# Turning x3 by 32x32 blocks and a DRAM round trip, Prelu on the edges, and small loads apart

## The chip, the cores and the metric

One Trainium2 chip; the program runs on 8 of its cores, each on its own sixteenth of 128 graphs (16 graphs, in 8 pairs). The metric is device time in microseconds (us) of the slowest core. Engines: PE (matmul), DVE (VectorE), ACT (ScalarE), POOL (GpSimd) and SP (SyncE, which here only issues DMAs).

## The reference, cut to what matters

Four graph layers follow one another, each with a residual and a layer norm; x is 128 graphs of 128 nodes and 256 features in float32, adj 128x128 per graph.

```python
x = _layernorm(x + _L0_gnn_ref(x, adj, W), axis=-1)                        # x1
x = _layernorm(x + _L1_gnn_ref(x, adj, nodemask, Wqk, Wv), axis=-1)        # x2
x = _layernorm(x + _L2_gnn_ref(x, adj, W1, b1, gamma, beta, W2, b2), axis=-1)   # x3
x = _layernorm(x + _L3_gnn_ref(x, adj, Wv, bv, aw, ab, Wk, bk), axis=-1)   # out

def _L3_gnn_ref(X, A, Wv, bv, aw, ab, Wk, bk):          # X is x3
    Xw = X @ Wv + bv
    sj = Xw @ aw[:d, 0]; si = Xw @ aw[d:, 0]
    e = leaky_relu(sj[:, None, :] + si[:, :, None] + ab[0], negative_slope=0.2)
    alpha = A * exp(e)
    transition = alpha / (sum(alpha, axis=-1, keepdims=True) + 1e-12)
    for k in range(3):
        H = H + Xk @ Wk[k] + bk[k];  Xk = transition @ Xk
    return relu(H)
```

## The kernel before, in words

Each core works on 8 pairs of graphs. A pair's activations are tiles of 128 nodes x (2 graphs x 256 features), 128x512 in float32. A matmul contracts over partitions, so each layer first turns its input: features on partitions, nodes in the free dimension. Each float32 product is made as three products of parts (`three`, L719 to L723: hi x hi, lo x hi, hi x lo), so a turned tile is rounded to its hi part on ACT and the rest is made by a subtraction on DVE or POOL.

Nothing is scheduled at run time. Every engine has one straight program, written out as a table of tasks: PE_ORDER (L23), DVE_ORDER (L46), ACT_ORDER (L81), POOL_ORDER (L109) and SP_ORDER (L122). `convolve:2@1` means task convolve of pair 2, into PSUM bank 1. An engine works through its table in order, and each task waits on semaphores for the tasks that make its inputs and for those that read the buffer it overwrites. Further tables give each intermediate tile a buffer (unit). So a task that waits holds up all that stands behind it on its engine.

The tasks that matter here, for one pair. Layer 2 ends with convolve (PE), sum_x3, stats_x3, moments_x3 (DVE), root_x3 (POOL, the square root of the norm) and make_x3 (ACT, L1049). Layer 3 starts with flip_x3, four 128x128 transposes against the identity on PE (L741) into a PSUM bank; round_x3T on ACT (L1039) makes the hi part from the bank and split_x3T on DVE (L1237) the lo part. hop_two_a and hop_two_b, spread_scores (PE) follow; sum_edges (ACT, L1140) adds si and sj, leak_edges (DVE, L1384) is max(0.2 e, e), exp_edges (ACT) and weigh_edges (DVE, with adj_c, loaded on SP at L540) go on to the transition matrix, then flip_edges, hop_one, hop_zero and the output norm.

Small inputs come by load_rows (L567): vectors (15 KB), b1 (256 KB, one row broadcast to 128 partitions), b2 (128 KB, broadcast) and ab (0.5 KB, broadcast) are four DMAs that count on one semaphore. Its readers wait for all four (16 x 4): make_scores (PE, L767), weigh_w2 and bias_x2 (POOL) and mask_w (DVE). make_scores reads only vectors; b1 is read by scale_a and scale_b (DVE) in layer 2, b2 by bias_x2, ab by copy_scores.

Of the kernel before, what the change touches and what calls it, by code (L numbers as in the profile page):

```python
# [23 lines left out]
    neighbors:0@0 self:0@1 mixer:0@2 aggregate:0@3 mixer:1@4 neighbors:1@5 mixer:2@6 self:1@7 aggregate:1@0 neighbors:2@2  # L24
    mixer:3@4 self:2@3 aggregate:2@1 self:3@5 mixer:4@6 make_g:0@2 neighbors:3@4 make_scores:0@0 self:4@7 neighbors:4@1
    flip_x1:0@3 self:5@0 neighbors:5@4 keys:0@6 flip_x1:1@2 aggregate:3@1 aggregate:4@3 weigh:0@4 mixer:5@6 mixer:6@1
    mixer:7@3 neighbors:6@5 neighbors:7@4 keys:1@7 flip_x1:2@6 aggregate:5@2 values:0@1 values:1@3 keys:2@5 flip_x1:3@4
    flip_x1:4@2 weigh:1@0 weigh:2@6 aggregate:6@7 keys:3@5 keys:4@0 flip_x1:5@4 weigh:3@2 spread:1@6 weigh:4@5 self:6@7
    keys:5@0 gather_w:1@2 values:2@6 weigh:5@4 values:3@5 values:4@7 make_mean:0@0 spread:3@2 values:5@1 mix:0@3 self:7@4
    mix:1@0 hidden_a:0@3 hidden_b:0@2 gather_w:3@0 aggregate:7@3 flip_x1:6@0 hidden_b:1@2 flip_h_b:0@6 flip_h_a:0@5  # L30
    hidden_a:1@3 keys:6@0 values:6@4 mix:2@3 weigh:6@2 flip_h_b:1@5 spread:5@0 project:0@6 flip_x1:7@2 hidden_a:2@3 mix:3@5
    gather_w:5@0 keys:7@6 hidden_b:2@2 weigh:7@3 hidden_b:3@0 convolve:0@7 flip_h_b:2@5 flip_h_a:1@6 flip_h_a:2@1
    hidden_a:3@2 mix:4@3 spread:7@7 mix:5@5 values:7@2 hidden_b:4@0 gather_w:7@7 hidden_a:4@3 hidden_b:5@5 flip_x3:0@7
    project:1@6 flip_h_a:3@1 flip_h_a:4@3 hop_two_b:0@0 flip_h_b:3@4 flip_h_b:4@2 hop_two_a:0@7 mix:6@6 hidden_a:5@1
    spread_scores:0@3 mix:7@4 project:2@2 flip_h_b:5@1 flip_h_a:5@3 hidden_b:6@5 hidden_b:7@6 hidden_a:6@0 hidden_a:7@7
    flip_edges:0@4 convolve:1@2 convolve:2@1 flip_h_b:6@3 flip_h_a:6@0 project:3@5 project:4@7 flip_x3:1@6 flip_h_b:7@2
    flip_h_a:7@1 project:5@3 project:6@0 flip_x3:2@5 hop_two_b:1@7 convolve:3@2 hop_two_a:1@6 hop_two_a:2@1
    spread_scores:1@3 convolve:4@0 hop_one:0@5 hop_two_b:2@2 convolve:5@4 convolve:6@3 spread_scores:2@6 flip_edges:1@7
    project:7@0 flip_x3:3@5 flip_x3:4@4 hop_one:1@1 flip_x3:5@2 hop_two_a:3@3 hop_two_a:4@6 hop_two_b:3@7 hop_two_b:4@0
    hop_two_a:5@5 spread_scores:3@4 spread_scores:4@1 convolve:7@2 hop_two_b:5@3 flip_edges:2@7 flip_x3:6@4 hop_zero:0@0  # L40
    spread_scores:5@6 hop_zero:1@1 hop_two_b:6@2 hop_two_a:6@7 flip_x3:7@4 flip_edges:3@0 flip_edges:4@6 hop_one:2@3
    spread_scores:6@5 flip_edges:5@1 hop_two_a:7@4 hop_one:3@0 hop_two_b:7@2 hop_zero:2@7 spread_scores:7@5 flip_edges:6@3
    hop_zero:3@6 hop_one:4@1 hop_one:5@0 flip_edges:7@2 hop_zero:4@4 hop_one:6@7 hop_one:7@5 hop_zero:5@3 zero_a:7@6
    hop_zero:6@1 zero_b:7@0"""

DVE_ORDER = """  # L46
    split_wb:0 split_first_a:0 split_first_b:0 count_edges:0 split_wa:0 invert_count:0 count_edges:1 split_xwb:0
    sum_degree:0 invert_count:1 make_dn:0 count_edges:2 invert_count:2 make_dn:1 invert_degree:0 add_x1:0 split_xwb:1
    count_edges:3 invert_count:3 make_dn:2 sum_degree:1 split_xwb:2 count_edges:4 sum_degree:2 invert_count:4 make_dn:3
# [12 lines left out]
    scale_a:3 scale_b:3 max_w:7 moments_h:2 moments_x3:0 split_zT:4 invert_w:7 split_zT:5 stats_h:3 split_h_a:1 split_h_a:2
    moments_h:3 scale_a:4 scale_b:4 sum_x2:6 sum_x2:7 stats_x2:6 stats_x2:7 moments_x2:6 moments_x2:7 split_x3T:0
    scale_projected:1 split_h_a:3 split_h_a:4 stats_h:4 split_h_b:3 moments_h:4 bias_scores:0 split_h_b:4 scale_a:5
    scale_b:5 leak_edges:0 split_zT:6 split_xw2:0 split_zT:7 stats_h:5 scale_projected:2 moments_h:5 split_h_b:5 split_h_a:5
    weigh_edges:0 invert_rows:0 scale_a:6 scale_b:6 scale_a:7 scale_b:7 sum_x3:1 sum_x3:2 stats_x3:1 split_h_b:6
    moments_x3:1 split_h_a:6 stats_x3:2 scale_projected:3 moments_x3:2 stats_h:6 stats_h:7 moments_h:6 moments_h:7
    scale_projected:4 split_h_b:7 split_x3T:1 split_h_a:7 scale_projected:5 scale_projected:6 split_x3T:2 sum_x3:3
    bias_scores:1 stats_x3:3 split_edgesT:0 split_xw2:1 sum_x3:4 leak_edges:1 stats_x3:4 weigh_edges:1 moments_x3:3
    invert_rows:1 moments_x3:4 split_hop:0 bias_scores:2 sum_x3:5 split_xw2:2 sum_x3:6 stats_x3:5 leak_edges:2 moments_x3:5  # L70
    stats_x3:6 split_edgesT:1 moments_x3:6 scale_projected:7 split_x3T:3 split_x3T:4 weigh_edges:2 invert_rows:2 split_hop:1
# [173 lines left out]
def ranks():  # L245
# [6 lines left out]
    return found  # L252


RANK = ranks()
SHARED = {task: name for name, tasks in TOGETHER.items() for task in tasks}


# [1247 lines left out]
```

## Time and profile before

| | |
|---|---|
| time, median of 3 runs | 216.16 us (213.69 to 217.08) |
| the profiled execution, its own time | 216.44 us |
| span of its slowest core (core 6) | 214.7 us |
| spans of the 8 cores | 209.5 to 214.7 us |
| PE busy on core 6 | 200.2 us, 1536 matmuls |
| DVE, ACT, POOL busy | 157.3, 144.4, 123.2 us |
| HBM read, written | 12.21 MB, 2.10 MB |

A busy share is an average over the whole span. The stretches of the run have different limits: the first 40 us are those in which most of the inputs land, the middle is layers 1 to 3 of pairs in different stages, and the last few us are the norm and the store of the last pair. A wait is told with what ended it. The granted clock is what the chip let TensorE run at, as a share of its full 2.4 GHz.

### The profile page before, as it was taken

The page shows a single profiled execution, that of the slowest core. Times are in us where ns is not written, and L with a number is a line of the kernel's source. Part 1 is how long each engine was busy: PE and PEld are TensorE (multiplying, and loading weights), DVE is VectorE, ACT ScalarE, POOL GpSimd, SP SyncE. Part 2 cuts the span into 40 slices and gives each one's busy share as a digit, 9 for nine tenths or more (in the row PEclk, how much of TensorE's full clock was granted, in tenths as well). Part 3 has the DMA queues.
Part 4 walks back from the last instruction along what each step waited for, and adds up shares of the span by engine and source line. Part 5 has one row for each costly group of instructions (what it writes and reads, how often), then busy time and mean ns, then how long its engine had stood idle before and what let it go on. Part 6 is the DMA issues. An engine that isn't in the chain of part 4 may idle for free.

```text
span 214.7 us, 4754 instructions; the slowest of 8 cores (209.5 to 214.7 us)
## 1 busy us (share of the span) xinstructions
PE 200.2 (93%) x1536; PEld 192.8 (90%) x1536; DVE 157.3 (73%) x526; ACT 144.4 (67%) x330; POOL 123.2 (57%) x233
## 2 busy tenths in 40 slices
PE   4789949999999999999999999999999999999980
PEld 4679949999999998999889997999999999999970
DVE  1546618478566668999999999995997897775372
ACT  3597835899974287994784983672588779663412
POOL 3299919898999894875581574376244224030233
PEclk9999985999999999999999999999999999999997
DMA  4999889547520000000000000000000003101103
GB/s 116 261 308 256 71 179 280 181 127 186 127 52 3 2 0 5 0 0 0 3 2 0 3 2 5 24 0 0 5 24 19 8 24 102 52 29 71 49 3 147
DMA packets 10261, 14.62 MB, mean 68 GB/s; under 512 B 1398, under 2 KB 5884, under 8 KB 10236
## 3 DMA queue, kind: packets, MB, share of 16 engines
q1 hardware_dynamic: 10236, 14.31, 24.7%
q8 instruction: 13, 0.21, 0.4%
q14 instruction: 12, 0.10, 0.2%
HBM read 12.21 MB, written 2.10 MB: 67 GB/s over the span
## 4 chain that ended last, share of the span: by engine, by line
PE 82%; DMA 9%; SPq 3%; POOL 1%; DVE 1%; issue 1%; ACT 0%; POOLq 0%
PE bank L721 22%; PE bank L722 21%; PE bank L723 21%; DMA ab_all<-in_ab 6%; PE bank L897 3%; PE bank L837 3%; PE bank L878 3%; PE bank L741 3%; DMA units_middle<-in_w 3%; SPq L557 1%; PE bank L948 1%; PE bank L941 1%; PE bank L966 1%; POOL units_split_half L627 1%; PE bank L771 1%; PE bank L868 1%
## 5 line engine op out<-in xcount | busy, mean ns | idle before, releaser
L721 PE MATMUL bank<-w_hi,units_split 128*128 128x256 f32 (+1 forms) x160 | 52.3, 327 | 2.4 <-DVE w_lo L1196 1.5
L722 PE MATMUL bank<-w_lo,units_split 128*128 128x256 f32 (+1 forms) x160 | 49.9, 312 | 0.0
L723 PE MATMUL bank<-w_hi,units_split 128*128 128x256 f32 (+1 forms) x160 | 49.8, 311 | 0.0
L1237 DVE TENSOR_TENSOR units_split<-bank,units_split 128x512 fp32r<-128x512 f32 x40 | 27.2, 686 | 13.4 <-ACT units_split L1039 12.6
L721 PEld LDWEIGHTS bank<-w_hi,units_split 128*128 128x128 f32 x160 | 31.4, 196 | 4.0 <-DVE w_lo L1196 1.7
L723 PEld LDWEIGHTS bank<-w_hi,units_split 128*128 128x128 f32 x160 | 31.3, 196 | 1.4
L722 PEld LDWEIGHTS bank<-w_lo,units_split 128*128 128x128 f32 x160 | 31.5, 197 | 1.0
L1049 ACT ACTIVATE units_middle<-units_middle,offset,rstd 128x256 f32<-128x256 f32 x48 | 25.9, 600 | 9.3 <-POOL offset L660 9.1
L655 POOL TENSOR_TENSOR mean_minus<-moments,minus_one 128x2 f32<-128x2 f32 x31 | 6.2, 199 | 42.4 <-DVE moments L1260 42.4
L1039 ACT ACTIVATE units_split<-bank 128x512 fp32r<-128x512 f32 x40 | 23.5, 599 | 9.5 <-PE bank L723 6.1
L657 POOL TENSOR_TENSOR rstd<-variance_eps,minus_half 128x2 f32<-128x2 f32 x39 | 27.2, 697 | 3.1
L721 PE MATMUL bank<-units_split,units_split_half 128*128 128x256 f32 x64 | 18.7, 292 | 0.0
L721 PE MATMUL bank<-wk_hi,units_split 128*128 128x256 f32 x64 | 18.3, 286 | 0.0
L1252 DVE BATCH_NORM_STATS2 stats<-units_middle 128x6 f32<-128x256 f32 x48 | 17.5, 412 | 1.0 <-POOL units_middle L681 1.0
L723 PE MATMUL bank<-wk_hi,units_split 128*128 128x256 f32 x64 | 18.1, 283 | 0.0
L722 PE MATMUL bank<-units_split,units_split_half 128*128 128x256 f32 x64 | 18.0, 282 | 0.0
L722 PE MATMUL bank<-wk_lo,units_split 128*128 128x256 f32 x64 | 18.0, 281 | 0.0
L723 PE MATMUL bank<-units_split,units_split_half 128*128 128x256 f32 x64 | 18.0, 280 | 0.0
L633 POOL TENSOR_TENSOR units_split<-units_middle,units_split 128x512 fp32r<-128x512 f32 x8 | 10.3, 1288 | 7.9 <-ACT units_split L1058 7.9
L1049 ACT ACTIVATE y_out<-y_out,offset,rstd 128x256 f32<-128x256 f32 x14 | 7.6, 596 | 9.5 <-POOL offset L660 9.5
L1346 DVE SCALAR_TENSOR_TENSOR units_wide<-bank,dn_col,b_all 128x512 f32<-128x512 f32 x16 | 11.3, 746 | 1.6 <-PE bank L723 1.4
L721 PEld LDWEIGHTS bank<-units_split,units_split_half 128*128 128x128 f32 x64 | 12.2, 191 | 0.1
(166 smaller groups left out, 615.7 us busy)
## 6 DMA issues: line engine op xcount, KB each, us to landing
xT_in<-in_nodes_t SPq DMA_DIRECT2D x8, 256.0 KB, 8.9
x_in<-in_nodes SPq DMA_DIRECT2D x8, 256.0 KB, 5.1
out<-y_out SPq DMA_DIRECT2D x7, 256.0 KB, 2.0
adjT_in<-in_nodes_t SPq DMA_DIRECT2D x8, 128.0 KB, 8.1
adj_in<-in_nodes_t SPq DMA_DIRECT2D x8, 128.0 KB, 6.6
masks_in<-in_nodes SPq DMA_DIRECT2D x8, 128.0 KB, 4.8
units_wide<-in_w SPq DMA_DIRECT2D x2, 512.0 KB, 5.2
adj_c<-in_nodes_t SPq DMA_DIRECT2D x8, 128.0 KB, 2.6
```

The costliest lines, as they stand in the source:

```text
L633: pool.tensor_tensor(flat(of(lo, t)), flat(of(full, t)), flat(of(hi, t)).bitcast(F32), ALU.subtract).then_inc(S[task], 1)
L657: last = pool.tensor_tensor(rstd[:, norm, t.pair], variance_eps[:, norm, t.pair], minus_half[:], ALU.pow)
L721: pe.matmul(dst, rows[0], columns[0], start=start, stop=False)
L722: pe.matmul(dst, rows[0], columns[1], start=False, stop=False)
L723: return pe.matmul(dst, rows[1], columns[0], start=False, stop=stop)
L741: last = pe.transpose(bank[:, at:at + P], src[:, b, c * P:(c + 1) * P], ident[:, :])
L837: last = pe.matmul(bank[:, b * N:(b + 1) * N], of(keysT, t)[:, c, b], of(x1T, t)[:, c, b], start=c == 0, stop=c == FC - 1)
L1039: act.activation(as_row(of(dst, t)), bank_of(source, t)[:, 0:width], ACT.Copy)\
L1049: last = act.activation(x, x, ACT.Identity, bias=offset[:, norm, t.pair, b:b + 1], scale=rstd[:, norm, t.pair, b:b + 1])
L1237: dve.tensor_tensor(as_row(of(lo, t)), bank_of(source, t)[:, 0:width], as_row(of(hi, t)).bitcast(F32), ALU.subtract)\
L1252: last = dve.bn_stats(stats[:, norm, t.pair, b], of(NORMED[norm], t)[:, b])
L1346: dve.scalar_tensor_tensor(of(hidden, t)[:, b], bank_of(product, t)[:, :], dn_col[:, t.pair, b:b + 1], b1_all[:], ALU.mult, ALU.add).then_ ...
```

## The change

- For pairs 1 to 6 (`BY_BLOCKS`), flip_x3 and split_x3T go. block_x3 on DVE turns x3 by 32x32 blocks, each in its place. send_x3 on SP writes the tile to DRAM in 8 DMAs, one for each 32 partitions of each graph: 256 runs of 128 B each, so that in DRAM the blocks stand in their turned places. SP waits until all 8 have landed and then issues fetch_x3, one DMA of 256 KB. round_x3T on ACT reads the fetched tile in SBUF in place of the PSUM bank, and lower_x3T on POOL makes the lo part. Pairs 0 and 7 keep flip_x3 and split_x3T.
- sum_edges uses Prelu with slope 0.2 in place of Identity; leak_edges goes; exp_edges waits for sum_edges.
- load_rows is four tasks with a semaphore each, and each reader waits for what it reads. vectors keeps about its place in SP's program, ab comes a few loads later, b2 and b1 late, b1 as the last of the loads.
- All five order tables, the table of units and that of banks are new.

On PE 1536 matmuls become 1512; DVE has 8 instructions of 128x256 and 6 of 128x512 fewer and 6 block transposes more; POOL has 6 of 128x512 more; ACT has as many as before; SP issues 54 DMAs more.

```diff
+BY_BLOCKS = dict(x1=(), x3=(1, 2, 3, 4, 5, 6))
-    keys:5@0 gather_w:1@2 values:2@6 weigh:5@4 values:3@5 values:4@7 make_mean:0@0 spread:3@2 values:5@1 mix:0@3 self:7@4
+    values:5@5 make_mean:0@0 keys:6@4 mix:0@2 weigh:6@1 values:6@0 mix:1@4 hidden_a:0@3 spread:5@7 hidden_b:0@2 mix:2@1
...
+            def send(name):
+                def go(t):
+                    sp.wait_ge(S["block_" + name], count("block_" + name, t.pair))
+                    there = scratch[name][BY_BLOCKS[name].index(t.pair)]
+                    for a in range(4):
+                        for b in range(PAIR):
+                            sp.dma_start(there[:, :, :, b, a].rearrange("k j c i -> j c k i"), of(blocks[name], t)[32 * a:32 * a + 32, b])\
+                                .then_inc(sent[name][BY_BLOCKS[name].index(t.pair) % 2], 16)
+                return go
+            def fetch(name):
+                def go(t):
+                    n = BY_BLOCKS[name].index(t.pair)
+                    free(sp, name + "T_turned", t)
+                    wait_sent(sp, name, t.pair)
+                    sp.dma_start(flat3(of(turned[name], t)), scratch[name][n].rearrange("k j c b a i -> (k j) (c b a i)"))\
+                        .then_inc(fetched[name][n % 2], 16)
+                return go
...
-                load_rows=load("load_rows", None, (vectors[:], vectors_in), (b1_all[:], b1.partition_broadcast(P)),
-                               (b2_all[:], b2.partition_broadcast(P)), (ab_all[:], ab.partition_broadcast(P))),
+                load_vectors=load("load_vectors", None, (vectors[:], vectors_in)),
+                load_b1=load("load_b1", None, (b1_all[:], b1.partition_broadcast(P))),
+                load_b2=load("load_b2", None, (b2_all[:], b2.partition_broadcast(P))),
+                load_ab=load("load_ab", None, (ab_all[:], ab.partition_broadcast(P))),
...
+            def lower_turned(name, hi, lo):
+                def go(t):
+                    pool.wait_ge(S[f"round_{name}T"], count(f"round_{name}T", t.pair))
+                    pool.tensor_tensor(flat3(of(lo, t)), flat3(of(turned[name], t)), flat3(of(hi, t)).bitcast(F32), ALU.subtract)\
+                        .then_inc(S[f"lower_{name}T"], 1)
+                return go
...
+            def wait_split(name, t):
+                task = f"lower_{name}T" if t.pair in BY_BLOCKS[name] else f"split_{name}T"
+                pe.wait_ge(S[task], count(task, t.pair))
...
                 pe.wait_ge(LOADED["load_two"], 16 * 2)
-                pe.wait_ge(LOADED["load_rows"], 16 * 4)
+                pe.wait_ge(LOADED["load_vectors"], 16)
...
-                    pe.wait_ge(S["split_x3T"], t.done())
+                    wait_split("x3", t)
...
+            def turned_source(name, t):
+                if t.pair in BY_BLOCKS[name]:
+                    wait_fetched(act, name, t.pair)
+                    return flat3(of(turned[name], t))
+                act.wait_ge(S["flip_" + name], count("flip_" + name, t.pair))
+                return bank_of("flip_" + name, t)[:, :]
+            def round_turned(name, hi):
+                def go(t):
+                    source = turned_source(name, t)
+                    free(act, name + "T", t)
+                    act.activation(flat3(of(hi, t)), source, ACT.Copy).then_inc(S[f"round_{name}T"], 1)
+                return go
...
-                    last = act.activation(of(edge, t)[:, b], bank_of("spread_scores", t)[:, b * P:(b + 1) * P], ACT.Identity,
-                                          bias=scores[:, t.pair, b, 1:2])
+                    last = act.activation(of(edge, t)[:, b], bank_of("spread_scores", t)[:, b * P:(b + 1) * P], ACT.Prelu,
+                                          bias=scores[:, t.pair, b, 1:2], alpha=SLOPE)
...
-                act.wait_ge(S["leak_edges"], t.done())
+                act.wait_ge(S["sum_edges"], t.done())
...
+                dve.wait_ge(LOADED["load_ab"], 16)
...
+            def block(name):
+                def go(t):
+                    dve.wait_ge(S["make_" + name], t.done())
+                    free(dve, name + "_blocks", t)
+                    dve.transpose(as_row(of(blocks[name], t)), flat(of(NORMED[{"x1": N_X1, "x3": N_X3}[name]], t)))\
+                        .then_inc(S["block_" + name], 1)
+                return go
...
+                    dve.wait_ge(LOADED["load_b1"], 16)
...
-            def leak_edges(t):
-                dve.wait_ge(S["sum_edges"], t.done())
-                dve.scalar_tensor_tensor(flat(of(edge, t)), flat(of(edge, t)), SLOPE, flat(of(edge, t)), ALU.mult, ALU.max)\
-                    .then_inc(S["leak_edges"], 1)
```

Around the small loads the order on SP before is this (b_all is b1 and b2, 128x512 and 128x256):

```order
L520 DMA xT_in<-in_nodes_t 128x512
L557 DMA vectors<-in_vectors 128x30
L557 DMA b_all<-in_b 128x512
L557 DMA b_all<-in_b 128x256
L557 DMA ab_all<-in_ab 128x1
L524 DMA adjT_in<-in_nodes_t 128x256
L536 DMA masks_in<-in_nodes 128x256
L528 DMA adj_in<-in_nodes_t 128x256
```

And after the change, from the row ahead of vectors on:

```order
L553 DMA adj_in<-in_nodes_t 128x256
L601 DMA vectors<-in_vectors 128x30
L557 DMA x_in<-in_nodes 128x512
L545 DMA xT_in<-in_nodes_t 128x512
L557 DMA x_in<-in_nodes 128x512
L545 DMA xT_in<-in_nodes_t 128x512
L549 DMA adjT_in<-in_nodes_t 128x256
L601 DMA ab_all<-in_ab 128x1
```

The two loads of b have left this place for the end of the loads, and five loads of pairs' inputs stand between vectors and ab.

The end of SP's program before, with the loads of adj_c (L540) and the first stores:

```order
L557 DMA bk_in<-in_bk 3x256 x2
L540 DMA adj_c<-in_nodes_t 128x256 x8
L544 DMA out<-y_out 128x512 x5
L549 DMA out<-y_out 128x256
L544 DMA out<-y_out 128x512 x2
```

After it, from the last load of b on (L577 is send_x3, L586 fetch_x3):

```order
L601 DMA b_all<-in_b 128x512
L565 DMA adj_c<-in_nodes_t 128x256 x2
L577 DMA x_turned<-units_middle 64x4x32 x8
L586 DMA units_middle<-x_turned 128x512
L577 DMA x_turned<-units_middle 64x4x32 x8
L586 DMA units_middle<-x_turned 128x512
L565 DMA adj_c<-in_nodes_t 128x256
L577 DMA x_turned<-units_middle 64x4x32 x8
L586 DMA units_middle<-x_turned 128x512
L565 DMA adj_c<-in_nodes_t 128x256
L577 DMA x_turned<-units_middle 64x4x32 x8
L565 DMA adj_c<-in_nodes_t 128x256
```

Eight sends and a fetch of each pair now stand between the loads of adj_c, in the one queue, the fetch directly behind its sends or behind one adj_c.

On POOL the lower parts stand between the roots of the norms (L709 to L714) and the lo parts of projected and others (L680); this is the stretch with the first of them, lower_x3T:1 (L686), after the change:

```order
L680 TENSOR_TENSOR units_split<-units_middle,units_split 128x512
L680 TENSOR_TENSOR units_split_half<-units_narrow,units_split_half 128x256
L686 TENSOR_TENSOR units_split<-units_middle,units_split 128x512
L680 TENSOR_TENSOR units_split<-units_middle,units_split 128x512
L710 TENSOR_TENSOR variance_eps<-moments,eps_col 128x2
L711 TENSOR_TENSOR rstd<-variance_eps,minus_half 128x2
L709 TENSOR_TENSOR mean_minus<-moments,minus_one 128x2
```

The L680 behind it is split_projected:3; before the change no L686 stood there.

## Rows read from the trace of the kernel before

**Rows 1.** The page's head and its first part, core 6.
```profile
span 214.7 us, 4754 instructions; the slowest of 8 cores (209.5 to 214.7 us)
...
PE 200.2 (93%) x1536; PEld 192.8 (90%) x1536; DVE 157.3 (73%) x526; ACT 144.4 (67%) x330; POOL 123.2 (57%) x233
```

**Rows 2.** Span and mean granted clock of single cores.
```profile
core 1: 209.6 us, clock 0.994
core 2: 209.5 us, clock 0.997
...
core 5: 211.8 us, clock 0.983
...
core 7: 210.7 us, clock 0.995
```

**Rows 3.** PE's waits, core 6: us in total, times, longest us.
```profile
PE bank L771 <- DMA ab_all<-in_ab: 3.0, 1, 3.0
```

**Rows 4.** Busy time by stretch, core 6: us, PE PEld DVE ACT POOL, PEclk, DMA, GB/s.
```profile
30.00:34.00 4.00, 3.61 (x19) 3.64 (x20) 2.15 (x11) 0.97 (x4) 1.92 (x2) 0.61 0.98 315
34.00:38.00 4.00, 4.00 (x22) 4.00 (x22) 2.86 (x14) 2.18 (x7) 3.76 (x7) 0.54 0.95 253
```

**Rows 5.** The same view of core 2.
```profile
20.00:30.00 10.00, 10.00 (x80) 9.75 (x79) 6.98 (x34) 7.25 (x20) 8.40 (x13) 1.00 0.88 225
```

**Rows 6.** Timeline of SP, core 6: start us, us, queue, line, load.
```profile
14.69 0.91 SPq L557 DMA_DIRECT2D vectors<-in_vectors  x1
15.64 1.91 SPq L557 DMA_DIRECT2D b_all<-in_b  x2
```

**Rows 7.** The chain that ended last, by time: start us, us, what.
```profile
17.59 12.66 DMA ab_all<-in_ab
...
142.77 0.44 PE bank L741 x4
```

**Rows 8.** Busy time by stretch, core 6, columns as in rows 4.
```profile
40.00:60.00 20.00, 20.00 (x173) 19.98 (x172) 13.63 (x51) 18.75 (x43) 18.16 (x32) 1.00 0.51 131
...
120.00:140.00 20.00, 19.97 (x141) 18.07 (x140) 19.59 (x45) 13.51 (x28) 9.80 (x15) 1.00 0.03 9
140.00:160.00 20.00, 20.00 (x170) 19.90 (x169) 17.02 (x55) 11.85 (x28) 10.72 (x22) 1.00 0.03 8
...
180.00:200.00 20.00, 20.00 (x171) 20.00 (x170) 12.41 (x43) 11.64 (x29) 4.41 (x13) 1.00 0.14 54
```

**Rows 9.** Timeline, core 6: convolve:2's last product, make_x3:2, flip, split.
```profile
135.63 0.28 PE L723 MATMUL bank<-units_split,units_split_half 128*128 128x256 f32 x1
...
142.59 1.09 ACT L1049 ACTIVATE units_middle<-units_middle,offset,rstd 128x256 f32<-128x256 f32 x2 [0.54 <-POOL offset L660]
...
149.66 0.60 PE L741 MATMUL bank<-ident,units_middle 128*128 128x128 f32 x4
...
150.93 0.69 DVE L1237 TENSOR_TENSOR units_split<-bank,units_split 128x512 fp32r<-128x512 f32 x1 [0.19 <-ACT units_split L1039]
```

**Rows 10.** Groups by line: busy us, mean ns of one, idle before, releaser.
```profile
L1237 DVE TENSOR_TENSOR units_split<-bank,units_split 128x512 fp32r<-128x512 f32 x40 | 27.2, 686 | 13.4 <-ACT units_split L1039 12.6 <-ACT units_middle L1073 0.4
...
L633 POOL TENSOR_TENSOR units_split<-units_middle,units_split 128x512 fp32r<-128x512 f32 x8 | 10.3, 1288 | 7.9 <-ACT units_split L1058 7.9
...
L1384 DVE SCALAR_TENSOR_TENSOR units_narrow<-units_narrow 128x256 f32<-128x256 f32 x8 | 4.2, 530 | 1.0 <-ACT units_narrow L1140 1.0
```

**Rows 11.** L540's instructions (ns min/median/max); DMA queue; issues: KB, median us to landing.
```profile
L540 SPq DMA_DIRECT2D adj_c<-in_nodes_t x8: 327/328/432, 58.0 to 177.2; - x8
...
q1 hardware_dynamic: 10236, 14.31, 24.7%
...
out<-y_out SPq DMA_DIRECT2D x7, 256.0 KB, 2.0
...
adj_c<-in_nodes_t SPq DMA_DIRECT2D x8, 128.0 KB, 2.6
...
vectors<-in_vectors SPq DMA_DIRECT2D x1, 15.0 KB, 7.8
```

More of the change, by code:

```diff
@@ L33 @@
[L33 to L37, printed above, removed]
@@ L241 @@
     moments_taken=("moments_x1", "moments_x2", "moments_h", "moments_x3", "moments_out"),
+    turned_rounded=("round_x1T", "round_x3T"), turned_split=("split_x1T", "split_x3T", "block_x1", "block_x3"),
+    turned_lowered=("lower_x1T", "lower_x3T", "mask_adj"), nodes_flipped=("flip_x1", "flip_x3"), keys_copied=("copy_x1T", "copy_keys"),
     roots_taken=("root_x1", "root_x2", "root_h", "root_x3", "root_out", "root_a", "root_b"))
@@ L247, in ranks @@
     found = {}
-    for name, tasks in TOGETHER.items():
-        for order in (PE_ORDER, DVE_ORDER, ACT_ORDER, POOL_ORDER):
-            mine = [word.split("@")[0] for word in order.split() if word.split(":")[0] in tasks]
-            found.update({(word.split(":")[0], int(word.split(":")[1])): n + 1 for n, word in enumerate(mine)})
+    for order in (PE_ORDER, DVE_ORDER, ACT_ORDER, POOL_ORDER):
+        passed = {}
+        for word in order.split():
+            task, pair = word.split("@")[0].split(":")
+            name = SHARED.get(task, task)
+            passed[name] = passed.get(name, 0) + 1
+            found[task, int(pair)] = passed[name]
     return found
+SHARED = {task: name for name, tasks in TOGETHER.items() for task in tasks}
 RANK = ranks()
-SHARED = {task: name for name, tasks in TOGETHER.items() for task in tasks}
 def count(task, pair):
-    if task in SHARED:
-        return RANK[task, pair]
-    return 1 if task in ONCE else pair // GROUP + 1 if task in GROUPED else pair if task in LATER else pair + 1
+    if task in GROUPED:
+        return pair // GROUP + 1
+    return RANK[task, 0 if task in ONCE and (task, pair) not in RANK else pair]
 def in_order(order):
@@ L293, in as_row @@
 def as_row(ap):
-    dims = " ".join("abc"[:len(ap.shape) - 1])
+    dims = " ".join("abcd"[:len(ap.shape) - 1])
     return ap.rearrange(f"p {dims} -> p ({dims})")
@@ L451, in graph_layers @@
         zeroed = sem("zeroed")
+        sent, fetched = ({name: [sem(f"{name}_{what}{i}") for i in range(2)] for name in BY_BLOCKS if BY_BLOCKS[name]} for what in ("sent", "fetched"))
+        scratch = {name: nc.dram_tensor(f"{name}_turned", [max(1, len(pairs)), 4, 32, FC, PAIR, 4, 32], F32, kind="Internal").ap()
+                   for name, pairs in BY_BLOCKS.items()}
         def by_slot(name, buffer):
@@ L471, in free_slot, with wait_sent, wait_fetched @@
                     eng.wait_ge(S[reader], count(reader, t.pair - slots))
+        def wait_sent(eng, name, pair):
+            n = BY_BLOCKS[name].index(pair)
+            eng.wait_ge(sent[name][n % 2], 16 * 4 * (1 if name in ("h_a", "h_b") else PAIR) * (n // 2 + 1))
+        def wait_fetched(eng, name, pair):
+            n = BY_BLOCKS[name].index(pair)
+            eng.wait_ge(fetched[name][n % 2], 16 * (n // 2 + 1))
         def free(eng, name, t):
             user = PLANS[SIZE[name]][1][name, t.pair]
-            if user:
+            if user and user[0] in ("x1_blocks", "x3_blocks"):
+                wait_sent(eng, user[0].removesuffix("_blocks"), user[1])
+            elif user:
                 for reader in READERS[SIZE[name]][user[0]]:
```

280 lines of the change are left out of this document (147 added, 133 removed).

## The prediction

> **What bounds the kernel now.** I read the page, then the span of each core, PE's waits, tables of busy time by stage, the chain of work that ended last and the durations by line. The page says that PE is busy for 200.2 of core 6's 214.7 us [rows 1]. By stage it is plainer: in the eight stretches of 20 us from 40 to 200 us PE is busy for 20.00 us each, but for 19.97 in one (four of the eight stand in [rows 8]). So between 40 and 200 us the time is the number of matmuls: 171 of them in the last 20 us, 20.00/171 = 0.117 us each. The other engines are off that path: VectorE reaches 19.59 of 20, the closest; POOL has 9.80 there.
>
> What PE loses it loses at the start, and not on each core. The longest of PE's waits is 3.0 us at L771 (make_scores) for ab, the 0.5 KB that load_rows asks for last [rows 3]: asked for at 17.59 it lands 12.66 us later, in the chain that ended last [rows 7], while vectors, asked for at 14.69, takes 7.8 [rows 6, 11]. What make_scores reads is vectors alone; it waits for the 384 KB of b as well, since one semaphore counts all four loads. Then comes a second loss: behind the wait the granted clock is 0.61 and 0.54 of full speed for 4 us each, between the levels 1.2 and 2.4 GHz, while PE is nearly always busy [rows 4]: 4 x 0.39 + 4 x 0.46 = 3.4 us at full speed. Core 2 has no such wait; from 20 to 30 us it is busy 10.00 of 10 at 1.00 [rows 5]. The spans fit: cores 1, 2, 5 and 7, which show no wait for ab, have 209.6, 209.5, 211.8 and 210.7, mean 210.4, against 214.7 [rows 2].
>
> **The change, part by part.** The sum is against the profiled run's own time, 216.44 us, which is 1.7 more than its span and 0.3 more than the median of 216.16.
>
> *The flips of pairs 1 to 6.* Four transposes a pair leave PE, 24 in all; one flip takes 0.44 us in the chain that ended last [rows 7]: 6 x 0.44 = **-2.6**. PE has no slack there, so that is on the path as long as nothing comes late in their place.
>
> *Small loads apart.* make_scores now waits for vectors alone, which stands as far ahead as before; b2 and b1 go to the end of the loads, where bias_x2 and scale_a ask for them some tens of us later, ab goes to a copy on VectorE. On core 6 the wait and the slow clock together are 3.0 + 3.4 = 6.4, but other losses were hidden beside them, so I take what the cores without that wait show: 214.7 - 210.4 = **-4.3**, bounds -2.9 (core 5) and -5.2 (core 2) [rows 2].
>
> *The round trip of x3.* It is on no engine's bound by its work, but it is long. Old, for pair 2: make_x3 ends at 143.68, the flip at 150.26, split_x3T at 151.62 [rows 9]. The new chain behind make_x3: block_x3, one 128x512 VectorE instruction that no row shows, 0.69 by L1237 (bounds 0.53, L1384's for half the elements, and 1.29, POOL's for the shape) [rows 10]; seven issues on SP ahead of the eighth at 0.43 each, the longest of L540 (bounds 0.33, its shortest, and 0.95, half of the 1.91 that the two loads of b needed on a full queue) [rows 6, 11]; landing of the last 2.6, as adj_c, the longer of the two late rows, since these pieces are short (bounds 2.0 as out, and for all eight 10.6, below) [rows 11]; fetch 2.6; round with its handover 0.67, as between flip and split in [rows 9]; lower_x3T on POOL 1.29 [rows 10]; two more handovers, to VectorE and to SP, of 0.19, as between round and split [rows 9]. Sum 0.69 + 3.01 + 2.6 + 2.6 + 0.67 + 1.29 + 0.38 = 11.2 us. From the end of convolve:2 (135.91) to that of make_x3 are 7.8 us [rows 9]; I take them for all pairs, so convolve to hop_two needs 19.0. The new PE order gives it: between convolve and the first hop_two of pairs 1 to 6 stand 216, 156, 180, 196, 196 and 188 matmuls, by 0.117 us 25.3, 18.3, 21.1, 22.9, 22.9 and 22.0 us (before, pair 2 had 138, 16.1 us). Pair 2 is 0.7 late, the others are not: **+0.7**.
>
> SP does these in turn and cannot ask for the next while it waits for eight sends to land: a pair holds it for U = 3.01 + 2.6 + 0.43 = 6.0 us. From the end of convolve:2 to that of convolve:6 are 202 matmuls, 23.6 us, one pair in 5.9. So SP is just kept up with, and above that each us of U counts five times by pair 6: it is late by (U - 6.0) + 4 x (U - 5.9) - 3.0, where 3.0 is its slack, 22.0 - 19.0. At U = 6.0 nothing remains. Behind a late fetch stand, on ACT, round_x3T:1 ahead of round_projected:3 and relu_hidden:6, and on POOL lower_x3T:1 ahead of split_projected:3, for which PE's project and convolve wait; so a late round trip delays the sources of the next ones too, and is not made up. adj_c and the stores queue there too, and both have time.
>
> *What leaves VectorE.* Eight leak_edges are 4.2 us and six split_x3T 6 x 0.69; six block_x3 add about that [rows 10]. All but 4.2 us is even, and PE, at 20.00 of 20, waited for VectorE nowhere there; off the path, 0. Prelu does the work in the ACT instructions that were there, 0; the built program has one table load, as before. POOL gets 6 x 1.29 = 7.7 us where it has 9.80, 10.72 and, at the end, 4.41 of 20 [rows 8], hidden unless a norm's root queues behind one, which would cost at most 1.29 in a chain with 3.0 of slack. New orders: the same work, 0; tail 0.
>
> **Sum:** 216.44 - 2.6 - 4.3 + 0.7 = 210.2 us.
>
> **A rule against the change.** The new write is in pieces of 128 B, 256 in each send and 2,048 in a pair. The profile shows none such; its hardware queue moved 10,236 packets in 24.7% of 16 engines' span [rows 11], 0.247 x 16 x 214.7 / 10,236 = 83 ns each, so 2,048 of that price are 2,048/16 x 0.083 = 10.6 us for a pair, while the 128 packets of out land in 2.0. The Trainium skill, page "DMA: Bandwidth & Descriptors", section Specifications, says that a transfer wants 512 B or more for full rate and that shorter ones are read, changed and written back. An estimate from that page, 128 B counted as 512 B, would make the data of a pair 1 MB, four landings of out, 8.0 us: U = 8.0 + 2 x 0.43 = 8.9, and 216.44 - 6.9 + 2.9 + 12.0 - 3.0 = 221.4 instead of 210.2. No run here shows it yet. The mechanism stands below as the fourth case, with the bounds from rows.
>
> **The rivals.** (a) The forecast, 210.2: both gains come, the round trip is just hidden; its own range is 207.5 to 213. Chance 0.52.
>
> (b) The start stays as it was: PE comes in another order to its first products, and its wait for vectors or xT, or the half clock, takes the place of that for ab. For: vectors has the same 4.9 MB of loads ahead of it, and lands at about 14.69 + 7.8 = 22.5 of a PE that then needs work; against: core 2 ran through the same stretch at 1.00 [rows 5]. Then the -4.3 is lost: 214.6. Chance 0.13.
>
> (c) Sends are somewhat dearer: an issue of 0.64, halfway between the bounds, gives U = 8 x 0.64 + 2.6 = 7.7, pair 6 late by 1.7 + 7.2 - 3.0 = 5.9, in place of the 0.7: 209.5 + 5.9 = 215.4. For: 256 pieces where adj_c has 128; against: nothing else is on the queue (DMA share 0.03 between 120 and 160 us [rows 8]). The gain of the start pays for the loss in the middle. Chance 0.19.
>
> (d) The other side: sends hold SP's turn. At 0.95 an issue U = 10.2 and pair 6 is late by 4.2 + 17.2 - 3.0 = 18.4: 227.9. At 83 ns a packet U = 10.6 + 2 x 0.43 = 11.5, late by 24.9: 234.4. Slower by 2% means over 220.5, which this reaches from U = 8.7 on. For: the price of a mean packet; against: that is mostly the price of a full queue and of packets of 14.31 MB / 10,236 = 1.4 KB, eleven times these. Chance 0.16.
>
> **How the numbers follow.** Two per cent is about what a measurement of this kernel can tell from no change: below 211.8 is faster, above 220.5 slower. Of (a) 0.47 lies below 211.8, the rest of it, (b) and (c) are within 2%: 0.05 + 0.13 + 0.19 = 0.37; (d) is 0.16. The range goes from 207.0 (core 2's start, no late pair, flips in full: 216.44 - 2.6 - 5.2 = 208.6, and 1.6 for the waits of POOL and DVE at the start that may go too) to 217.0 (c and 1.5); it leaves out (d) and 0.04 below.
>
> **What would show it.** Start: no wait at make_scores for ab, and the granted clock at 1.00 between 20 and 40 us; if it falls there, the step on loads was wrong. Flips: 24 rows fewer at the transposing line, PE without gaps from 40 to 200 us. Round trip: time from make_x3's end to that of lower_x3T 11.2 us, a pair's turn on SP 6.0; waits of PE's hop_two for POOL's lower_x3T of under 1 us in all. If those waits are long and grow from pair 2 to 6, SP's turn is the bound and the forecast fails; if ACT or POOL waits for the fetch and PE for project, the queue behind it carried the loss.

## The result, and the profile after

The changed kernel is slower: 224.36 us median (223.33 to 227.06) against 215.22, a ratio of 1.0399 (95% interval 1.0337 to 1.0461). The forecast was 210.2. The profiled execution took 223.43 us, its slowest core (core 4) 221.6. In some executions, of the kernel before too, some cores run at a granted clock near 0.85 for most of the span and are 10 us or more longer, so the ratios below leave such executions out, and where all executions of a kernel had such cores only its other cores are read.

The page of the changed kernel, slowest core (head, busy time, its hardware queue, the chain that ended last):

```profile
span 221.6 us, 4773 instructions; the slowest of 8 cores (218.1 to 221.6 us)
...
PE 200.9 (91%) x1512; PEld 193.1 (87%) x1512; DVE 155.0 (70%) x518; ACT 145.4 (66%) x330; POOL 130.7 (59%) x239
...
q1 hardware_dynamic: 24156, 17.46, 30.5%
...
PE 54%; DMA 12%; SPq 10%; DVE 7%; ACT 6%; issue 5%; POOL 4%; POOLq 0%; ACTq 0%; DVEq 0%
```

PE is busy for about as long as before [rows 1], with 24 matmuls fewer, in a span 6.9 us longer: it is idle more. The chain goes through PE for 54% only; SP's sends (L577) and the DMAs of send and fetch are in it. Cores without a wait for ab before are long now too, core 1 by 8.5 us [rows 2]:

```profile
core 1: 218.1 us, clock 0.982
```

By stage, core 4 (columns as in rows 4):

```profile
20.00:40.00 20.00, 20.00 (x165) 19.79 (x164) 13.45 (x60) 18.11 (x49) 17.62 (x29) 1.00 0.76 204
...
120.00:140.00 20.00, 16.51 (x110) 15.43 (x109) 16.13 (x37) 9.77 (x18) 8.87 (x15) 0.91 0.14 28
140.00:160.00 20.00, 19.93 (x163) 19.46 (x161) 15.92 (x52) 11.77 (x27) 8.71 (x15) 1.00 0.34 67
160.00:180.00 20.00, 16.80 (x126) 16.56 (x126) 14.40 (x46) 12.07 (x30) 8.72 (x20) 0.91 0.35 71
180.00:200.00 20.00, 16.64 (x127) 16.25 (x126) 11.81 (x50) 13.56 (x41) 4.61 (x10) 0.91 0.17 49
```

The start is as forecast: from 20 to 40 us PE is busy throughout at 1.00, where core 6 had 0.61 and 0.54 [rows 4]; all eight cores do 165 or 166 matmuls there, where they did 112 to 159 before. The middle isn't: where PE had 19.97 to 20.00 of 20 [rows 8] it now lacks 3.49, 3.20 and 3.36 us in three stretches, and in each of these the granted clock is 0.91. Idle time from 120 to 200 us is 3.49 + 0.07 + 3.20 + 3.36 = 10.1 us, and the clock costs this core 3 x 20 x 0.09 = 5.4 more. 221.6 - 15.5 = 206.1, near the 207.8 (209.5 - 1.7) that the sum gave without a late pair. The clock's part is not the same on each core. Core 6, with a span of 219.4, lacks as much in the last two of these stretches and stays at 1.00:

```profile
160.00:180.00 20.00, 16.18 (x133) 15.65 (x132) 14.34 (x48) 11.10 (x26) 9.18 (x22) 1.00 0.35 75
180.00:200.00 20.00, 16.56 (x136) 15.96 (x135) 11.47 (x52) 14.18 (x41) 4.19 (x10) 1.00 0.24 70
```

What PE, then POOL and ACT, wait for (us in total, times, longest):

```profile
PE bank L779 <- POOL units_split L686: 4.4, 2, 3.2
PE bank L960 <- ACT units_wide L1197: 3.5, 1, 3.5
...
PE bank L779 <- DVE units_split_half L1316: 2.1, 1, 2.1
```

```profile
POOL units_split L686 <- ACT units_split L1129: 19.7, 6, 4.7
ACT units_split L1129 <- DMA units_middle<-x_turned: 14.2, 6, 4.3
```

ACT stands 14.2 us at round_x3T for the fetch, POOL 19.7 for ACT, and PE for POOL's lower part (L686), but also for relu_hidden of another pair (L960).

One such stall in the chain that ended last (start us, us, what), pair 1:

```profile
120.03 0.65 DVE units_middle L1363
120.70 0.68 SPq L577
...
125.70 2.73 DMA x_turned<-units_middle
128.50 3.07 DMA units_middle<-x_turned
...
132.74 0.96 ACT units_wide L1197
...
133.84 1.57 PE bank L960 x8
135.40 0.21 PE bank L779
...
137.90 0.12 PE bank L779
```

block_x3 ends at 120.7; of the eight sends the last is issued at 125.7 and lands 2.73 later, the fetch 3.07 after its issue at 128.50. Only then does ACT pass round_x3T:1, round_projected:3 and relu_hidden:6 (L1197), and PE's flip_h_b:6 starts at 133.84. Behind the stall matmuls stand 0.21 us apart until 137.8, and 0.12 from then on: 3.9 us at about half the clock, some 1.8 us on top of the 3.5 waited.

SP's program for pairs 4 to 6 (timeline), and the sends by line (ns min/median/max):

```profile
161.36 5.16 SPq L577 DMA_DIRECT2D x_turned<-units_middle  x8
166.56 1.80 SPq L565 DMA_DIRECT2D adj_c<-in_nodes_t  x1
169.28 0.33 SPq L586 DMA_DIRECT2D units_middle<-x_turned  x1
169.66 5.16 SPq L577 DMA_DIRECT2D x_turned<-units_middle  x8
...
177.12 5.17 SPq L577 DMA_DIRECT2D x_turned<-units_middle  x8
```

```profile
L577 SPq DMA_DIRECT2D x_turned<-units_middle x48: 574/611/1263, 120.7 to 181.7; - x48
```

From the first send of pair 5 to that of pair 6 are 7.46 us, from pair 4 to 5 8.30 (an adj_c held up among them); eight sends take 5.16, 0.645 each. Only here does SP go from one pair to the next without a wait for block_x3. Ahead of pairs 2, 3 and 4 it waits for block_x3, ahead of pair 4 from 155.81 to 161.36, and that wait comes from the fetch of pair 3 by way of ACT's queue (timeline of POOL, ACT and DVE):

```profile
156.24 0.20 POOL L714 TENSOR_TENSOR offset<-mean_minus,rstd 128x2 f32<-128x2 f32 x1
158.97 0.63 ACT L1129 ACTIVATE units_split<-units_middle 128x512 fp32r<-128x512 f32 x1 [3.57 <-DMA units_middle<-x_turned]
159.51 1.08 ACT L1112 ACTIVATE units_middle<-units_middle,offset,rstd 128x256 f32<-128x256 f32 x2
160.62 0.71 DVE L1363 STREAM_TRANSPOSE units_middle<-units_middle 128x512 f32<-128x512 f32 x1 [2.58 <-ACT units_middle L1112]
```

What make_x3:4 (L1112) reads is ready at 156.44, but ACT's program has it behind round_x3T:3 (L1129), which stands 3.57 us for its fetch. On all eight cores ACT waits there, 1.9 to 3.6 us, and goes on to make_x3:4 without a gap.

### The profile page after: what moved, and what is told of

The parts are those of the page before. It is cut to its first block, busy times and chain, and to the rows that moved or that the text cites. A ratio compares the mean times of both kernels' runs of the same rounds, so it can differ in the third digit from the quotient of the medians.

```text
span 221.6 us, 4773 instructions; the slowest of 8 cores (218.1 to 221.6 us)
## 1 busy us (share of the span) xinstructions
PE 200.9 (91%) x1512; PEld 193.1 (87%) x1512; DVE 155.0 (70%) x518; ACT 145.4 (66%) x330; POOL 130.7 (59%) x239
## 4 chain that ended last, share of the span: by engine, by line
PE 54%; DMA 12%; SPq 10%; DVE 7%; ACT 6%; issue 5%; POOL 4%; POOLq 0%; ACTq 0%; DVEq 0%
PE bank L779 14%; PE bank L780 14%; PE bank L781 13%; SPq L577 10%; DMA x_turned<-units_middle 5%; DMA units_middle<-x_turned 5%; PE bank L900 3%; PE bank L941 3%; DVE stats L1331 2%; DMA units_middle<-in_w 2%; PE bank L960 2%; PE bank L799 1%; PE bank L931 1%; ACT units_middle L1112 1%; DVE units_middle L1363 1%
## 5 line engine op out<-in xcount | busy, mean ns | idle before, releaser
L779 PE MATMUL bank<-w_hi,units_split 128*128 128x256 f32 (+1 forms) x160 | 50.9, 318 | 0.0
L781 PE MATMUL bank<-w_hi,units_split 128*128 128x256 f32 (+1 forms) x160 | 49.0, 307 | 0.0
L779 PEld LDWEIGHTS bank<-w_hi,units_split 128*128 128x128 f32 x160 | 30.7, 192 | 1.4 <-issue 0.2
L781 PEld LDWEIGHTS bank<-w_hi,units_split 128*128 128x128 f32 x160 | 30.6, 191 | 1.5
L780 PEld LDWEIGHTS bank<-w_lo,units_split 128*128 128x128 f32 x160 | 30.7, 192 | 1.0
L1316 DVE TENSOR_TENSOR units_split<-bank,units_split 128x512 fp32r<-128x512 f32 x34 | 23.0, 684 | 12.1 <-ACT units_split L1102 7.9
L1112 ACT ACTIVATE units_middle<-units_middle,offset,rstd 128x256 f32<-128x256 f32 x48 | 26.1, 602 | 2.2 <-POOL offset L714 2.2
L779 PE MATMUL bank<-wk_hi,units_split 128*128 128x256 f32 x64 | 18.9, 295 | 2.1 <-DVE units_split_half L1316 2.1
L686 POOL TENSOR_TENSOR units_split<-units_middle,units_split 128x512 fp32r<-128x512 f32 x6 | 7.7, 1280 | 19.7 <-ACT units_split L1129 19.7
L779 PE MATMUL bank<-units_split,units_split_half 128*128 128x256 f32 x64 | 19.1, 298 | 0.0
L781 PE MATMUL bank<-wk_hi,units_split 128*128 128x256 f32 x64 | 18.6, 290 | 0.0
L709 POOL TENSOR_TENSOR mean_minus<-moments,minus_one 128x2 f32<-128x2 f32 x31 | 6.2, 198 | 21.0 <-DVE moments L1339 21.0
L780 PE MATMUL bank<-units_split,units_split_half 128*128 128x256 f32 x64 | 18.5, 288 | 0.0
L781 PE MATMUL bank<-units_split,units_split_half 128*128 128x256 f32 x64 | 18.3, 286 | 0.0
L1102 ACT ACTIVATE units_split<-bank 128x512 fp32r<-128x512 f32 x24 | 14.1, 592 | 4.5 <-PE bank L781 3.2
L680 POOL TENSOR_TENSOR units_split<-units_middle,units_split 128x512 fp32r<-128x512 f32 x8 | 10.3, 1290 | 9.4 <-ACT units_split L1136 9.4
L779 PE MATMUL bank<-w_two_hi,units_split 128*128 128x258 f32 x32 | 10.7, 336 | 4.5 <-POOL units_split L686 4.4
L779 PEld LDWEIGHTS bank<-wk_hi,units_split 128*128 128x128 f32 x64 | 12.5, 195 | 2.3 <-issue 2.3
```

What stands on the lines that cost most here:

```text
L680: pool.tensor_tensor(flat(of(lo, t)), flat(of(full, t)), flat(of(hi, t)).bitcast(F32), ALU.subtract).then_inc(S[task], 1)
L686: pool.tensor_tensor(flat3(of(lo, t)), flat3(of(turned[name], t)), flat3(of(hi, t)).bitcast(F32), ALU.subtract)\
L779: pe.matmul(dst, rows[0], columns[0], start=start, stop=False)
L780: pe.matmul(dst, rows[0], columns[1], start=False, stop=False)
L781: return pe.matmul(dst, rows[1], columns[0], start=False, stop=stop)
L1102: act.activation(as_row(of(dst, t)), bank_of(source, t)[:, 0:width], ACT.Copy)\
```

## The experiments

Two theories of where the loss comes from stood at the start: **the round trip is late** (its sends hold SP too long, and all that waits for the fetch is late), or **the new orders** lose on their own. Within the first: is it the sends' price, the wait for DRAM, or the tasks queued behind the wait? Ratios are against the kernel before, run on the same chip.

**Nobody waits for the fetch.** The changed kernel, with

```diff
-                    wait_fetched(act, name, t.pair)
-                    return flat3(of(turned[name], t))
+                    act.wait_ge(S["block_" + name], count("block_" + name, t.pair))
+                    return flat(of(x3, t))
```

and x3 for turned[name] in lower_x3T too.

> The changed kernel, where the hi and lo parts of x3 of pairs 1 to 6 are made from x3 itself, as it lies, unturned, as soon as block_x3 is done; sends and fetches still run, and nobody waits for the fetch but the next user of its buffer. (exp takes its input times 1/64, so that the unturned scores stay finite.) If the late round trip is the whole loss, PE's waits of 10 us and the slow clock behind them go: 208 to 211 us. If the new orders, or POOL's six instructions more, lose on their own: 218 us or more.

Measured: 213.23 and 213.64 us (two of six executions), ratio 0.987 (0.982 to 0.992), some 11 us less than the changed kernel, on the same orders and with all its sends. So the loss is the lateness, and the orders alone do not lose. It ends 2 us above the range named. What is left has to do with the sends too: adj_c comes late behind them in SP's queue, and PE waits at flip_edges (core 5):

```profile
DVE units_narrow L1476 <- DMA adj_c<-in_nodes_t: 2.2, 1, 2.2
PE bank L1013 <- ACT units_narrow L1232: 1.6, 1, 1.6
```

**One plain send.**

```diff
-                    for a in range(4):
-                        for b in range(PAIR):
-                            sp.dma_start(there[:, :, :, b, a].rearrange("k j c i -> j c k i"), ...)
+                    sp.dma_start(there.rearrange("k j c b a i -> (k j) (c b a i)"), as_row(of(blocks[name], t)))
```

> The changed kernel with one plain send of 256 KB in rows of 2 KB in place of eight in pieces of 128 B; the fetch then brings x3 in a wrong order (exp times 1/64 as above). SP's turn for a pair falls from 7.4 to about 2.0 + 2 x 0.33 = 2.7 us, the chain from make_x3 to lower_x3T from 13.5 to about 8.5 us. If the eight sends are what is dear: 209 to 213 us. If the wait for DRAM and the tasks queued behind it on ACT and POOL are what counts, whatever the sends cost: 217 us or more.

The median of 227.66 us is set by cores like core 0 below; what the change does is read from the others:

```profile
core 0: 225.5 us, clock 0.851
...
core 2: 205.9 us, clock 0.997
...
core 7: 205.1 us, clock 0.997
```

```profile
L575 SPq DMA_DIRECT2D x_turned<-units_middle x6: 319/320/333, 119.9 to 164.9; - x6
```

Over the four executions those others have spans of 204.7 to 209.2 us, where the cores of the changed kernel have 218.1 to 221.6 in its profiled execution: some 12 us less. The send is issued in 0.32 us. With the wait for DRAM and ACT's and POOL's queues kept, and only the sends cheaper, the loss is gone on these cores; a ratio of whole executions is not to be had from this run.

**round_x3T:1 and lower_x3T:1 moved back.**

```diff
-    ... round_mixer:7 round_x3T:1 round_projected:3 relu_hidden:6 round_h_a:5 round_h_b:5
+    ... round_mixer:7 round_projected:3 relu_hidden:6 round_h_a:5 round_h_b:5 round_x3T:1
-    lower_x3T:1 split_projected:3
+    split_projected:3 lower_x3T:1
```

> The changed kernel with round_x3T:1 on ACT moved behind round_projected:3, relu_hidden:6, round_h_a:5 and round_h_b:5, and lower_x3T:1 on POOL behind split_projected:3; nothing else. The stall of 3.5 us at flip_h_b:6 and the slow clock of 1.8 us behind it should go. If tasks queued behind the fetch are the loss of their own: about 5 us less, 218 to 219. If SP's turn sets the pace of pairs 2 to 6, that gain is given back as a longer wait for pairs 3 to 6: 222 to 224 us.

Measured: 224.76 us, ratio 1.037 (1.026 to 1.047): no change. The wait at L960 is gone, and PE's wait for lower_x3T has grown from 4.4 to 9.3 us:

```profile
PE bank L779 <- POOL units_split L686: 9.3, 5, 2.9
```

So the place of pair 1's two tasks only decides who waits, and the expected gain of 5 us was given back by later pairs. That the queue on ACT does nothing is not shown: round_x3T:3 was left ahead of make_x3:4, and stood 4.4 us for its fetch there in this run too.

**Eight sends in rows of 1 KB.**

```diff
-sp.dma_start(there[:, :, :, b, a].rearrange("k j c i -> j c k i"), ...)
+sp.dma_start(there.rearrange("k j c b a i -> (k j) (c b a i)")[32 * a:32 * a + 32, b * F:(b + 1) * F], ...)
```

> The changed kernel with the same eight sends of 32 partitions, but each writes 32 rows of 1 KB in place of 256 pieces of 128 B (x3 comes back in a wrong order, exp times 1/64 as before). If the pieces make a send dear, an issue falls from 0.61 to about 0.33 us, SP's turn from 7.4 to about 5.2, and the time to 210 to 214 us. If the number of DMAs does, the issue stays near 0.6 us and the time near 223.

Measured: 213.57 us, ratio 0.990 (0.987 to 0.993). The sends by line:

```profile
L577 SPq DMA_DIRECT2D x_turned<-units_middle x48: 302/421/1399, 123.6 to 173.9; - x48
```

Eight take 3.57 us in place of 5.16. So of the 0.645 us that a send holds SP, 0.2 come from having 256 pieces of 128 B in place of 32 of 1 KB. That is 1.6 us a pair, with landing (1.6 for 2.0) 2.0 us, and it is worth some 11 us of the kernel's time.

**Half of the sends from ACT.** A task send_half:k on ACT, a task or two behind make_x3:k, with the four sends of the second graph; SP keeps those of the first.

> The changed kernel with the sends of the second graph of each pair issued from ACT, a task or two behind make_x3, and those of the first from SP: SP's turn falls from 7.4 to 4 x 0.65 + 2.0 + 0.33 = 5.0 us, the way from make_x3 to lower_x3T from 13.5 to about 11, and ACT gets 24 issues of 0.65, 15.6 us, where it is busy 12 of 20. If SP's turn is what sets the pace: 211 to 216 us. If it is the wait for DRAM, or the queue on ACT: 219 or more.

Measured: 222.11 us, ratio 1.027 (1.021 to 1.032). SP's turn did fall, to 4.95 us for pair 2 (sends start 140.49, fetch 145.44), but ACT pays (ns min/median/max of an issue):

```profile
L1129 ACTq DMA_DIRECT2D x_turned<-units_middle x24: 577/641/892, 122.4 to 181.3; - x24
```

24 x 0.64 = 15.4 us on an engine that others wait for: ACT's issues are 14.7% of the chain from 118 to 200 us. The time lies in the range that was named for the wait for DRAM or the queue on ACT. But the price of an issue was moved to ACT, not saved, so the run does not tell these from SP's turn.

**Four sends in pieces of 512 B.** The four blocks that go to the same partitions are put side by side, the DRAM tile is [4, 32, 4, 128], and the readers of the fetched tile go through it by runs of 32:

```diff
-                    dve.transpose(as_row(of(blocks[name], t)), flat(...))
+                    out_blocks = as_row(of(blocks[name], t)).rearrange("p (k c b i) -> p c k b i", k=4, c=FC, i=32)
+                    for c in range(FC):
+                        last = dve.transpose(out_blocks[:, c], of(x3, t)[:, :, c * P:(c + 1) * P].rearrange("p b (k i) -> p k b i", k=4))
...
+                    for a in range(4):
+                        sp.dma_start(there[:, :, a].rearrange("k j x -> j k x"),
+                                     as_row(of(blocks[name], t))[32 * a:32 * a + 32].rearrange("j (k x) -> j k x", k=4))
```

> The changed kernel with another order of the blocks: block_x3 (two instructions of 128x256) puts the four blocks of both graphs that go to the same partitions side by side, so a send is 32 partitions x 4 pieces of 512 B, four sends in place of eight, and ACT and POOL read the fetched tile by runs of 32. The same x3, turned. If the short pieces and their number of DMAs are the loss: an issue of 0.33 to 0.43 us, SP's turn 4 x 0.43 + 2.0 + 0.33 = 4.1, the way from make_x3 to lower_x3T about 10 us, and 209 to 212 us, faster than the kernel before. If any round trip through DRAM with its wait in SP's, ACT's and POOL's programs costs more than it saves: 215 us or more.

Measured: 210.94 us, ratio 0.972 (0.967 to 0.977): faster than both kernels. Page and SP's timeline of pairs 5 and 6:

```profile
span 209.6 us, 4755 instructions; the slowest of 8 cores (204.6 to 209.6 us)
...
PE 197.5 (94%) x1512; PEld 190.1 (91%) x1512; DVE 154.0 (73%) x524; ACT 145.3 (69%) x330; POOL 131.0 (62%) x239
```

```profile
163.64 1.76 SPq L582 DMA_DIRECT2D x_turned<-units_middle  x4
166.81 0.34 SPq L592 DMA_DIRECT2D units_middle<-x_turned  x1
167.19 0.43 SPq L571 DMA_DIRECT2D adj_c<-in_nodes_t  x1
168.78 1.74 SPq L582 DMA_DIRECT2D x_turned<-units_middle  x4
```

A pair's sends hold SP for 1.76 us, from the sends of pair 5 to those of pair 6 are 5.14 with an adj_c between. PE's longest wait behind the first products is short:

```profile
PE bank L785 <- DVE units_split_half L1323: 0.6, 1, 0.6
```

**The flips kept, in the new orders.** BY_BLOCKS empty for x3; flip_x3:k and split_x3T:k set into the tables, e.g.

```diff
-    ... hidden_b:6@2 project:3@3 convolve:2@4
+    ... hidden_b:6@2 project:3@3 flip_x3:1@6 convolve:2@4
```

> The changed kernel without the round trip: flip_x3 on PE and split_x3T on VectorE for all pairs, set into the new orders where the unhindered run with one plain send needed x3; no sends, fetches, blocks or lower_x3T. If the round trip alone is the loss, the start's gain of the new orders is left and six flips come back (2.6 us): 209 to 212 us, faster than both kernels. If the new orders lose on their own: 216 us or more.

Measured: 214.93 us, ratio 0.996 (0.993 to 0.999). Neither theory's range: the orders don't lose, but they gain 0.4% only. Against the four sends it is 2.4%, 5 us, where the flips were counted at 2.6. The places chosen for the flips cost something as well: on every core PE waits 1.1 us at hop_one:1, and from 140 to 180 us it lacks some 1.5 us in all, where with the four sends it lacks 0.64. Two cores that start alike, with 121 matmuls in the first 20 us and 756 and 755 in the first 100, are core 7 of this run and core 5 of that with four sends:

```profile
core 7: 208.5 us, clock 0.994
```

```profile
core 5: 204.6 us, clock 0.996
```

They differ by 3.9 us; without the 0.9 of idle time 3.0 are left for the six flips.

**The small loads, in the kernel before.** Twice: the four loads on four semaphores with b1 and b2 moved to the end of the loads, and the four semaphores with every load where it was.

```diff
-    load_rows:0 load_adjT:6 load_masks:1
+    load_vectors:0 load_adjT:6 load_ab:0 load_masks:1          (b2, b1 late)
+    load_vectors:0 load_b1:0 load_b2:0 load_ab:0 load_adjT:6 load_masks:1   (second run)
```

> The kernel before, with the small loads apart alone (x3 still flipped on PE, leak_edges kept, the orders of before but for the four loads). If the step on loads was right, the wait of 3.0 us for ab and the slow clock behind it go: 4.3 us less, 210.5 to 212 us against 215.2. Rival: another wait for loads takes its place at the start and the time stays within 1 us of before.

> The kernel before, with a semaphore for each of the four small loads, and the loads themselves where they were. make_scores should not wait any more; if the time at the start is kept, 211 to 213 us. If the loads that come later (x and masks, at 40 to 60 us) only get waited for in its place, as the first run with the loads moved showed, within 2 us of before.

Measured: 218.68 us, ratio 1.013 (1.007 to 1.019), with the loads moved; 216.20 us, ratio 1.0006 (0.997 to 1.004), with the semaphores alone. PE's waits that have taken the place of [rows 3], in the first and in the second run:

```profile
PE bank L723 <- DVE units_split L1240: 5.2, 1, 5.2
```

```profile
PE bank L723 <- POOL units_split L625: 4.5, 2, 3.6
```

In the first it is at keys:3, behind masks asked for at 49.7 and landed 6.15 us later; in the second at self:5, for the lo part of an xT that was asked for at 19.2 and landed 13.8 us later. In both another load was waited for in place of ab.

**Prelu alone,** in the kernel before.

> The kernel before, with Prelu in sum_edges and without leak_edges, nothing else. VectorE has 4.2 us less to do off the path: within 1 us of before. If ACT pays for the other function (a table, or a longer instruction than 0.37 us), or PE did wait behind leak_edges: 2 us or more either way.

Measured: 216.41 us, ratio 0.998 (0.994 to 1.001). As expected, nothing.

## Why the prediction was wrong

**The step that failed is the round trip, +0.7**, and in it first one term: "seven issues on SP ahead of the eighth at 0.43 each". They take 0.61, 0.65 with the gap. For pair 5 SP's turn, from 169.66 to 177.12, is 4.55 us in place of 3.01 for seven issues, 2.06 in place of 2.6 for the landing, 0.38 for the fetch's issue, and 0.47 for an adj_c behind it, for which the sum had nothing: 7.5 in place of 6.0, over the 5.9 that the order leaves. Pair 1 needs 13.7 us from make_x3 to the end of lower_x3T (119.9 to 133.6) in place of 11.2. Besides the sends the fetch was too low, 2.7 to 3.9 for 2.6; block_x3 (0.70 for 0.69), round and lower (0.63 and 1.28) were right.

**The price of being late was also too low.** At U = 7.5 the prediction's own formula gives 1.5 + 6.4 - 3.0 = 4.9 and 214.4 us, the profiled run took 223.4. Three things were missing.

- The formula asks only whether x3 is there for hop_two, and counts SP's turns. But ACT came to round_x3T:1 at 127.9, 3.7 us ahead of the fetch; with the 11.2 us of the forecast it would still have stood for some 1.2 (an estimate: 3.7 - 2.5). And from pair 3 to pair 4 the loop closes through ACT, as shown above. The prediction named such a queue ("a late round trip delays the sources of the next ones too") and charged nothing for it.
- On core 4 three stretches have some 4 us at half clock each, 5.4 us in all; the text had seen this at the start and did not charge it for stalls in the middle. On core 6 only one has.
- The 7.8 us from convolve to make_x3, which the prediction took for all pairs, became 8.6 (pair 1: 111.3 to 119.9) to 15.7 us (pair 5: 152.3 to 168.0). Most of that is the new orders and not the lateness: where nobody waits for the fetch (core 5 of that run) the same pairs have 8.6 and 13.9 us. A step read from the old order was used for the new one.

The run with 1 KB rows shows how steep this is: 2.0 us less for a pair's sends, some 11 us less in all. That short pieces make the sends dear, and that this is the loss, is shown by the three runs with cheaper sends. How the loss divides between SP's turn and the longer way from make_x3 to lower_x3T stays open: a dearer send lengthens both, and no run parts them.

**The rivals.** (d) named the place, SP's turn, and the side, but set its threshold at U = 8.7 and its cause partly in the data at 83 ns a packet. (c) had the turn nearly right (7.7) and priced it at 215.4. The data are not it. While pair 1's eight sends are under way (120.7 to 128.4) the queue moves only these, and so with the four sends (123.6 to 126.9):

```profile
q1 hardware_dynamic: 2176, 0.26, 21.4%
```

```profile
q1 hardware_dynamic: 576, 0.26, 32.1%
```

That is 0.214 x 16 x 7.7 = 26.4 us of engine time for 256 KB in pieces of 128 B, 12 ns a packet in place of 83, or 1.6 us on 16 engines; in pieces of 512 B it is 0.321 x 16 x 3.3 = 16.9 us, 29 ns a packet. The Trainium skill, page "DMA: Bandwidth & Descriptors", section Specifications, says that transfers under 512 B are read, changed and written back. The estimate from it, 221.4, lies near the time, but by luck, as these rows speak against its way there: a packet of 128 B takes less than half of the time of one of 512 B, a send lands in 2.0 us, and most of what such pieces cost is paid at the issue on SP.

**The flips, -2.6,** are gone as said (24 matmuls fewer), and the two cores that start alike put them at about 3.0.

**The small loads, -4.3.** The symptom went as forecast, no wait for ab and 1.00 from 20 to 40 us, but the gain is not shown. Separate semaphores give 1.0006 by themselves, and with b1 and b2 late as well the old orders lose 1.3%. In the new orders, with the flips kept, all cores do 165 or 166 matmuls from 20 to 40 us, and the time is still only 0.4% less, not the 2% of the sum. One reason is that the sum let the mean of four cores stand for the slowest of eight: in that run core 7 does 121 matmuls in the first 20 us and core 6 does 81, behind a wait of 2.6 us at the first products, and their spans are 208.5 and 213.2. Flips, loads and orders together come near to what the sum had for them, -6.9: the kernel with four sends is 2.8%, 6.0 us, faster than the one before, and that has a round trip of its own in it. The new load order alone on the kernel before was not run.

**What was put at 0.** Prelu held (0.998), and so did POOL's six instructions of 1.28 us, which the kernel with four sends has too. The new orders did not: they make the way from convolve to make_x3 longer, as said.

## What to carry to other kernels

A chain through a queue is priced by what it holds the issuing engine for: count DMAs and pieces, take the issue time from a send of the same shape, and compare the turn with the pace at which the next one comes; here 2 us a pair were worth some 11 us. Then look at what stands behind the wait in the other engines' programs, above all at tasks that make the next input of the same chain, as make_x3:4 did here. Before giving up on such a chain, change the layout so that pieces get longer and fewer DMAs carry them. When a wait for a load is removed, look at which load would have been waited for next: here neither separate semaphores alone nor two loads moved to the end gained anything.

## What the runs showed of the hardware that was not expected

- On SP a DMA of 128 pieces of 2 KB is issued in 0.32 us, one of 256 pieces of 128 B in 0.61; in a row, sends of 32 pieces of 1 KB and of 128 pieces of 512 B both follow each other every 0.44 to 0.45 us (1.76/4 and 3.57/8), and on ACT the 256-piece send costs 0.64 of ACT's own time.
- 256 KB written to DRAM held the DMA engines for 26.4 us in all in pieces of 128 B, 16.9 in pieces of 512 B and 15.5 in rows of 1 KB (17.9% of 16 engines for 5.4 us): shorter pieces cost more, but far less than in proportion to their number.
- On core 4 a stall of PE of 3.5 us cost some 1.8 us more through the clock behind it. On core 6 a stall of 3.2 us did not: the matmuls behind it stand 0.12 us apart at 1.00.
